# Filler products on TensorE between the attention and the first expert tile

### What does this kernel compute?

```
def attention(x, adj, ...):               # x is layernorm(x)
    q = x @ Wq.T + bq; k = x @ Wk.T + bk; v = x @ Wv.T + bv
    a = q @ k.T * scale + adj + adj
    return softmax(a, axis=-1) @ v

def ffn(x, ...):                          # E = 8, K = 2, F = 1024
    xf = x.reshape(-1, D)
    logits = xf @ router_w
    gate_vals, idx = jax.lax.top_k(logits, K)
    gates = softmax(gate_vals, axis=-1)
    for e in range(E):
        h = relu(xf @ w1[e] + b1[e]) @ w2[e] + b2[e]
        y = layernorm(xf + h, gamma[e], beta[e])
        w = sum(where(idx == e, gates, 0.0), axis=-1)
        out = out + w[:, None] * y
    return out

x = x + attention(layernorm(x), ...)
x = x + ffn(layernorm(x), ...)
```

### What does the change do?

`keep_busy` gets the PSUM bank as an argument. It is called in four more places: with two products behind the logits of the last tile but one and again behind those of the last tile, with eight behind the rank products, and with four behind the bias products. The first three places use bank 2, the last bank 7. Nothing waits for a filler by a semaphore, but what follows on TensorE runs behind it.

```diff
-            def keep_busy(n):
+            def keep_busy(n, bank=7):
                 for _ in range(n):
-                    pe.matmul(psum[:, 7, :], ident[:], ident[:].unsqueeze(1).broadcast_to((P, BANK // P, P)),
+                    pe.matmul(psum[:, bank, :], ident[:], ident[:].unsqueeze(1).broadcast_to((P, BANK // P, P)),
                               start=True, stop=True)
...
             pe.wait_ge(logit_ready, T - 2)
             turn_xf(T - 2)
             logits(T - 2)
+            keep_busy(2, bank=2)
             pe.wait_ge(logit_ready, T - 1)
             turn_xf(T - 1)
             logits(T - 1)
-
+            keep_busy(2, bank=2)
 
             pe.wait_ge(member_ready, 1)
...
             m.then_inc(rank_done, 1)
+            keep_busy(8, bank=2)
 
             for h, (t0, t1) in enumerate(ROUTE_STEPS):
...
             m.then_inc(b1_done, 1)
+            keep_busy(4)
```

### Where does the old version spend its time?

The page is one execution under the profiler, slowest core; times in us unless marked ns, Lnnn a source line. Parts: engine busy times, 40 slices in busy tenths (PEclk is TensorE's granted clock), DMA queues, the critical chain, the costliest instruction groups (busy, mean ns, idle before and its releaser), DMA issues. The chain is left out here.

```text
span 393.0 us, 9167 instructions
## 1 busy us (share of the span) xinstructions
PE 352.2 (90%) x2648; PEld 332.9 (85%) x2648; DVE 280.6 (71%) x728; ACT 219.9 (56%) x483; POOL 192.2 (49%) x273
## 2 busy tenths in 40 slices
PE   6899899999999972889999999999999999999730
PEld 3788799999999961879999999999999999999720
DVE  5344566666766667637988888888889888898950
ACT  3364533333434321039788778787787877878500
POOL 1181000000000011147988888887887888886550
PEclk9589999999999995579999999999999999999965
DMA  8999712333231100617576656667566575765125
GB/s 248 368 349 382 283 36 98 111 100 118 99 118 51 59 31 12 215 40 243 168 221 160 227 156 224 167 165 222 152 217 178 163 223 150 217 176 137 16 27 154
DMA packets 29486, 63.69 MB, mean 162 GB/s; under 512 B 2608, under 2 KB 19598, under 8 KB 29312
## 3 DMA queue, kind: packets, MB, share of 16 engines
q1 hardware_dynamic: 22944, 55.13, 41.9%
q0 software_dynamic: 5568, 7.61, 10.7%
q10 hardware_dynamic: 960, 0.79, 0.6%
HBM read 56.81 MB, written 8.09 MB: 165 GB/s over the span
## 5 line engine op out<-in xcount | busy, mean ns | idle before, releaser
L606 PE MATMUL psum<-xT_slot,w_now 128*128 128x128 f32 x928 | 111.4, 279 | 2.9 <-ACT xT_slot L1127 1.7
L606 PEld LDWEIGHTS psum<-xT_slot,w_now 128*128 128x128 f32 x928 | 107.0, 193 | 8.1 <-issue 4.8
L1210 POOL TENSOR_TENSOR rstd<-var,minus_half 128x1 f32<-128x1 f32 x40 | 55.9, 1398 | 110.3 <-DVE var L787 108.7
L1136 ACT ACTIVATE hT_sb<-psum,b_tiles 128x128 f32<-128x128 f32 x232 | 65.8, 366 | 30.0 <-PE psum L606 16.6
L1260 POOL DMA_INDIRECT sum_rows<-y_out,row_now x29 | 47.9, 1650 | 5.9 <-issue 5.9
L1248 POOL TENSOR_TENSOR xb_slot<-x_slot,norm_sb 128x256 f32 (+1 forms) x29 | 47.6, 1642 | 5.7 <-PE psum L595 5.6
L1241 POOL DMA_INDIRECT x_slot<-xf_rows,token_now x27 | 36.3, 1345 | 7.7 <-DVE y_out L934 7.2
L615 PE MATMUL psum<-w_hi_even,h_hi_even 128*128 128x256 f32 x120 | 35.6, 297 | 2.1 <-DVE h_lo_even L955 2.1
L946 DVE TENSOR_TENSOR w_lo_even<-w_sb,w_hi_even 128x1024 fp32r<-128x1024 f32 x30 | 37.1, 1236 | 0.6 <-issue 0.6
L1122 ACT ACTIVATE w_hi_even<-w_sb 128x2048 fp32r x15 | 28.7, 1912 | 11.7 <-POOL tile_expert_i L1230 5.1
L946 DVE TENSOR_TENSOR w_lo_odd<-w_sb,w_hi_odd 128x1024 fp32r<-128x1024 f32 x28 | 34.1, 1218 | 1.3 <-ACT w_hi_odd L1122 1.3
(11 more groups left out here) (174 smaller groups left out, 811.5 us busy)
## 6 DMA issues: line engine op xcount, KB each, us to landing
w_now<-w SPq DMA_DIRECT2D x29, 1024.0 KB, 5.1
w_sb<-w SPq DMA_DIRECT2D x8, 1024.0 KB, 11.7
adj_sb<-adj SPq DMA_DIRECT2D x10, 677.0 KB, 4.0
norm_sb<-norm_rows SPq DMA_DIRECT2D x1, 3072.0 KB, 16.9
sum_rows<-x_res SPq DMA_DIRECT2D x11, 128.0 KB
out<-sum_rows SPq DMA_DIRECT2D x1, 1354.0 KB, 6.3
xf_rows<-xf_now SPq DMA_DIRECT2D x10, 128.0 KB
x_res<-x SPq DMA_DIRECT2D x1, 512.0 KB, 6.1
```

The costliest lines, as they stand in the source:

```text
L606: m = pe.matmul(psum[:, 2 * u + b, f * P:(f + 1) * P], w1_now[:, u, c, at:at + P], xT_slot[:, c, :], start=(c == 0), stop=(c == DC - 1))
L1136: m = act.activation(hT_sb[:, c * P:(c + 1) * P], psum[:, 2 * u + b, f * P:(f + 1) * P], ACT.Relu, bias=bias[:, c:c + 1])
L1210: pool.tensor_tensor(rstd2[:], var2[:], minus_half[:, 0:1], ALU.pow).then_inc(done, 1)
```

### How fast was the old version?

| | before |
|---|---|
| time, median of 3 runs | 391.58 us (391.07 to 395.17) |
| profiled execution: its own time | 394.77 us |
| profiled execution: span of the core | 393.0 us |
| TensorE (PE) busy | 352.2 us, 90% |
| VectorE (DVE) busy | 280.6 us, 71% |
| ScalarE (ACT) busy | 219.9 us, 56% |
| GpSimd (POOL) busy | 192.2 us, 49% |
| mean granted TensorE clock | 0.932 |

### What was predicted before the run?

After attention, VectorE's chain (logits, ranks, slots) bounds, then the first slot tile's gather, then TensorE from the first expert tile. Sum: +2.1 - 0.9 - 0.8 = +0.4 us; predicted 391.9 us, range 390.2 to 395.3.

### What happened to the run time?

The kernel now needs 0.58% more time.

| | before | after |
|---|---|---|
| time, median of 17 runs each | 392.88 us (391.07 to 396.05) | 395.01 us (392.83 to 397.33) |
| ratio after/before | | 1.0058, 95% interval 1.0031 to 1.0085 |
| profiled execution: span | 393.0 us | 392.8 us |
| mean granted TensorE clock in it | 0.932 | 0.959 |
| TensorE busy | 352.2 us, 90% | 359.6 us, 92% |

The change makes the kernel about 0.6% slower, 2.1 us (1.2 to 3.3 us by the interval), although TensorE is granted more of its clock. The two profiled spans are alike by chance. The first part of the kernel, which the change doesn't touch, ended 3.25 us earlier in the profiled execution of after: the logits of the last attention tile but one begin at 145.45 us before and at 142.20 us after, and the first softmax at 41.05 and 37.80 us.

What follows compares the result with a forecast made beforehand.

Steps and rivals of the forecast that it cites:

- The first fillers cost nothing: First two fillers, 1.7 us in a gap of 1.43 us: last transpose of xf moves 0.3 us, given back in the logits.
- The clock holds through the eight fillers: Behind the rank products: full clock should hold, 6.8 us of fillers in 6.00 us idle time, slot products catching up.
- The last four begin near 165.1 us instead of 167.5: Behind the bias products: the last four fillers begin earlier, the clock likeliest falling again about when they begin.
- They run mostly at half clock, 5.4 us: Last four fillers, 5.4 us: transpose of the gathered tile starts at 170.5 instead of 168.36, +2.1 us.
- The filler and the layer product behind them give back 0.86 + 0.82 us: Behind the gathered tile's transpose: the old filler gives back 0.86 us, the first layer product 0.82 us.
- With the full clock throughout: Last four fillers end at 168.6 us, cost 0.2 us, 1.7 us come back: about -1.2 us, 390.3.
- With the clock gone ahead of the eight fillers: Eight fillers last 13.7 us, overrun by 6 us or more; last four cost some 3 more, less 1.7: about 398 us.

### Why the prediction fell in its range and still missed the size

The forecast was 391.9 us, 0.3 us above the 391.58 us (three runs) that it started from, within a range of 390.2 to 395.3. The measured time of 395.01 us lies in that range and within 1%, and the kernel became slower, as forecast. But the move was 2.1 us (0.6%), clear of its interval and several times the forecast, and the stretch that the change touches grew by 3.14 us against +0.4. That the time is in the range owes more to the width of the range than to the sum.

All times "after the mark" below are counted from the start of the router logits of the last attention tile but one. Each comes from one profiled execution of each kernel.

**Main cause of the measured outcome.** The four fillers behind the bias products occupy TensorE for 6.18 us, 5.35 us of it at 1.2 GHz, and the transpose of the first gathered tile, which starts the expert stage, must wait behind them. It starts 5.11 us later. 1.97 us comes back, because this transpose, the filler that was there before and the first layer product then run at 2.4 GHz, and the remaining 3.14 us moves everything behind it. With these four taken out the kernel took 0.9995 of the time before (0.9968 to 1.0021); with them alone it took 1.0101 (1.0068 to 1.0134).

**The first fillers cost nothing: right.** Two fillers in a gap of 1.43 us should move the last transpose of the normalised rows by 0.3 us and the full clock should give it back. The transpose came 0.23 us later (2.27 against 2.04 us after the mark), the maximum over the logits 0.13 us earlier.

**The clock holds through the eight fillers: right.** They took 6.55 us, forecast 6.8, the slot products behind them started 0.25 us late and caught up. That brought almost no time, since VectorE's chain sets the pace in the routing: the token list was ready 0.1 us earlier.

**The last four begin near 165.1 us instead of 167.5: this step failed.** The forecast had the clock fall at about the moment when the last four begin, and so the full clock for the last slot products and the bias products. The granted clock fell 4.9 us before they began (159.15 against 164.04 us), between the slot products, where TensorE was busy for 0.87 of 2 us, and the bias products took 3.61 us, exactly as before. The fillers began 21.84 us after the mark where the forecast had 19.65 us. The profile before had rows that pointed to thin use of TensorE ahead of the bias products:

```profile
159.61 1.51 PE L579 MATMUL psum<-blk_hot,row_hot 128*128 128x90 f32 x6 [0.37 <-DVE row_hot L893]
161.49 2.44 PE L579 MATMUL psum<-blk_hot,row_hot 128*128 128x90 f32 x10 [0.37 <-DVE row_hot L893]
```

TensorE waits for each step of VectorE's slot chain, 1.88 us apart, and at the full clock its own products are shorter and the waits longer (0.87 us of product and up to 1.01 us of wait in the kernel after). With one more filler in each of those waits, the bias products took 1.96 us and the four began 19.93 us after the mark, close to the forecast's place.

**They run mostly at half clock, 5.4 us: right in kind, mis-sized.** They took 6.18 us. The start, 2.2 us later than forecast, and the 0.8 us of extra length add up in the transpose: +2.1 us forecast, +5.11 measured.

**The filler and the layer product behind them give back 0.86 + 0.82 us: right.** They gave 0.85 + 0.89, and the transpose itself 0.23, which the sum had left out.

**The two side cases do not add up from their own terms.** With the full clock throughout, 0.2 us lost and 1.7 us back make -1.5 us, where -1.2 stood. With the clock gone ahead of the eight fillers, 6 + 3 - 1.7 us make 7.3 us, about 399 us, where 398 stood. Neither case occurred.

**What could have been seen beforehand.** Before the change, the full clock came back 26.93 us after the mark, during real work: the old filler and the first layer product. The last four fillers begin only 1.07 us ahead of the point at which the transpose used to start, so, as an estimate, they can bring the clock forward by about that, and they cost four products. It came back after 27.19 us with the change, 26.58 with the last four alone and 26.71 with two in their place. With the first twelve and none of the last it came after 27.77 us, so against that kernel four brought it 0.6 us and two 1.1 us forward. These shifts come from single traces, and each is far below the price of its fillers (6.18 and 3.57 us).

The Trainium skill, "TensorE: Matmul & The Clock Gate", section "Part 1: The HAM clock gate (the "warmup" mystery)", states that the slow clock is the default and that activity releases it. The traces agree in that the full clock came back each time while TensorE worked without a wait; it was not there at once, as the first 5.35 us of the four fillers ran at 0.50. The same section says that what decides it runs freely, so that one kernel's point of change differs between executions. With the last four taken out, the clock came back 27.77 us after the mark against 26.93 before; that is in keeping with it, but one trace of each does not prove it.

### What carries over to other kernels?

In these runs a filler was free where the engine would have waited for about as long as the filler lasts at the clock it really gets (eight of 6.55 us in a wait of 6.00 us), and dear where it outlasted the wait. Ahead of work that starts a bound stage, compare the wait that is there (0.88 us here) with the price at the slow clock (1.71 us each), and ask how much earlier than the real work the filler can begin, for by the estimate above that is about all it can bring the clock forward. A full clock in a stretch that another engine paces brings next to nothing (0.1 us here). And when the first stage of a kernel varies by 3 us or more between executions, compare traces from a common event, not by their spans.

### What did the runs show of the hardware that had not been expected?

The clock fell while TensorE had no idle time. With one more filler ahead of each of the second to fourth slot steps it was busy throughout from 150 to 171 us, and the granted clock still fell at 167.42 us, 0.8 us after the end of the bias products, small ones of 8 rows by 29 columns, and in the midst of fillers. Being busy in the profile's sense was not enough to keep 2.4 GHz. The Trainium skill, "TensorE: Matmul & The Clock Gate", section "Part 1: The HAM clock gate (the "warmup" mystery)", names an idle stretch as what brings the slow clock; this run shows a fall without one, and the measurement decides. That the small products are the reason was not tested.

The first stage, the same in all these kernels, has several courses of the clock: in 8 to 16 us the mean was 0.53 in the profiled execution of the kernel before, 0.77 in that of after and 1.00 in that with fillers between the slot steps, and the last of them was the slowest up to the mark, 146.62 us against 145.45 and 142.20. So there a higher clock did not go with an earlier end. The whole times of the kernel before point the same way: of its 35 executions beside the experiments, the 28 with a mean clock of 0.940 to 0.941 took 390.89 to 393.96 us, and the five with 0.950 to 0.951 took 395.34 to 395.96 us. Why was not followed up.
